# Layernorm, graph convolution and routed experts: moving the first step's statistics, and loading a tile's numbers as four instead of three

## The edit

Two things are changed.

First, the load of `W` has a semaphore of its own (`gnn_loaded`). VectorE's first operations, which centre `W`, wait for that one alone; the bn_stats of the first step follow them, ahead of the wait for the other small loads, and the aggregation with the inputs of the power (`scale_inputs(0)`) comes right after the scaling by gamma, beta and b.

Second, `numbers` for a tile reads all four columns of its row of `given` (16 bytes) in place of the first three. The fourth is not used; GpSimd clears the table once.

```diff
-        SMALL_LOADS = 8 * 16
+        SMALL_LOADS = 7 * 16
...
-                r, lo, hi = numbers(given[q:q + 1, n, 0:3], PADROW)
+                r, lo, hi, _ = numbers(given[q:q + 1, n, :], PADROW)
...
+            nc.gpsimd.memset(given[:, :, :], 0).then_inc(given_zeroed, 1)
...
-            act.dma_start(W_sb[:, :], W).then_inc(small_loaded, 16)
+            act.dma_start(W_sb[:, :], W).then_inc(gnn_loaded, 16)
...
                 if n >= 1:
                     dve.wait_ge(given_ready, n)
+                else:
+                    dve.wait_ge(given_zeroed, 1)
...
-            dve.wait_ge(small_loaded, SMALL_LOADS)
+            dve.wait_ge(gnn_loaded, 16)
             nc.vector.reduce_sum(W_mean[:, :], W_sb[:, :], AX.X).then_inc(mean_ready, 1)
...
             nc.vector.tensor_scalar(centre[:, :], ident[:, :], -1.0 / P, None, ALU.add).then_inc(centre_ready, 1)
+            stats(0, 0)
+            stats(0, 1)
             dve.wait_ge(cols_ps, 1)
...
             dve.wait_ge(consts_ready, 1)
+            dve.wait_ge(small_loaded, SMALL_LOADS)
             nc.vector.tensor_scalar(gWr[:, :], Wr_sb[:, :], gamma_col, None, ALU.mult)
...
             nc.vector.tensor_scalar(b_wide[:, :], ones_f[:, :], b_col, None, ALU.mult).then_inc(scaled_ready, 1)
+            scale_inputs(0)
             dve.wait_ge(wrc_ps, 1)
...
             nc.vector.tensor_copy(V[:, ZC:UC - 1], H[0][:, 0:E]).then_inc(wrc_ready, 1)
-            stats(0, 0)
-            stats(0, 1)
-            scale_inputs(0)
             dve.wait_ge(fold_ps, 1)
```

More of the change, by code:

```diff
@@ L256, in b2_of @@
             return b2_bf[:, lo:hi + 1:hi - lo, :]
-        small_loaded, alpha_loaded, b2_loaded = sem("small_loaded"), sem("alpha_loaded"), sem("b2_loaded")
+        small_loaded, gnn_loaded, alpha_loaded, b2_loaded = sem("small_loaded"), sem("gnn_loaded"), sem("alpha_loaded"), sem("b2_loaded")
         w1_loaded, w2_loaded = sem("w1_loaded"), sem("w2_loaded")
@@ L289, in build @@
         taken_ready, taken_n_ready, done_ready = sem("taken_ready"), sem("taken_n_ready"), sem("done_ready")
-        given_ready = sem("given_ready")
+        given_ready, given_zeroed = sem("given_ready"), sem("given_zeroed")
         pads_sent = [sem(f"pads_sent{b}") for b in range(2)]
```

## The computation

```python
# graph layer, on xn = layernorm(x)
deg = adj.sum(-1); deg = where(deg != 0, deg, 1)
a = deg[:, :, None] ** -0.5 * adj * deg[:, None, :] ** -0.5 + max(alpha, 1e-10) * eye
x = x + einsum('bnf,pf->bnp', a @ xn, W) + b

# routed experts, on xn = layernorm(layernorm(x) without an affine part) * gamma + beta
w, e = softmax(top_2(xn @ Wr + br))
x = x + sum over the two experts e of  w_e * (gelu(xn @ W1[e] + b1[e]) @ W2[e] + b2[e])
```

## Baseline

| what | value |
| --- | --- |
| time, median of 3 runs (lowest to highest) | 563.39 us (561.5 to 565.04) |
| profiled execution: time, span | 566.2 us, 564.5 us |
| TensorE matmuls busy over the span | 486.2 us (86%) |
| VectorE, ScalarE, GpSimd busy | 376.7, 388.6, 360.8 us |
| TensorE busy in 100 to 180 us | 67.61 of 80 us, granted clock 0.89, DMA engines 0.77 busy |
| TensorE busy in 180 to 260 us | 74.50 of 80 us, granted clock 0.98, DMA engines 0.95 busy |
| TensorE busy in 260 to 340 us | 76.92 of 80 us, granted clock 0.98, DMA engines 0.86 busy |
| TensorE busy in 340 to 420 us | 68.13 of 80 us, granted clock 0.96, DMA engines 0.89 busy |
| TensorE busy in 420 to 490 us | 67.76 of 70 us, granted clock 0.98, DMA engines 0.82 busy |
| TensorE busy in 490 to 540 us | 50.00 of 50 us, granted clock 1.00, DMA engines 0.62 busy |

### Profiler output for the unedited kernel

One profiled execution on the slowest core, in us unless ns is written; L12 is line 12 of the kernel. 1 busy time (PEld: TensorE's weight loads), 2 busy tenths in 40 slices (PEclk: granted clock), 3 DMA queues, 4 the chain that ended last, 5 costly groups with the idle time before them and its releaser, 6 DMA issues. The chain is left out here.

```text
span 564.5 us, 16018 instructions
## 1 busy us (share of the span) xinstructions
PE 486.2 (86%) x3834; PEld 455.3 (81%) x3834; DVE 376.7 (67%) x1912; ACT 388.6 (69%) x1635; POOL 360.8 (64%) x379
## 2 busy tenths in 40 slices
PE   5787767588899899989899999986979999999990
PEld 4655655478799799989899998875978999999980
DVE  2658888976899789887899988666333444444440
ACT  2667777558698778878698987654555666676660
POOL 0704888854878788878878787777743444444441
PEclk9677787869899999999899999989998999999996
DMA  8919433187999899899997969797998787977400
GB/s 230 233 52 243 141 116 114 44 246 232 310 280 317 272 304 320 244 319 283 311 291 254 306 195 305 232 319 233 288 294 264 224 237 215 284 234 232 119 3 7
DMA packets 113060, 129.07 MB, mean 229 GB/s; under 512 B 15730, under 2 KB 75537, under 8 KB 112968
## 3 DMA queue, kind: packets, MB, share of 16 engines
q1 hardware_dynamic: 103120, 110.30, 66.6%
q0 software_dynamic: 9088, 17.60, 8.7%
q10 hardware_dynamic: 760, 0.15, 0.1%
HBM read 105.97 MB, written 23.84 MB: 230 GB/s over the span
## 5 line engine op out<-in xcount | busy, mean ns | idle before, releaser
L446 POOL DMA_INDIRECT out_dram<-o,xj x156 | 154.1, 988 | 103.6 <-DVE o L885 74.0
L605 ACT ACTIVATE h<-H,wj 128x128 f32<-128x128 f32 x512 | 146.5, 371 | 52.6 <-PE H L1059 51.6
L438 POOL DMA_INDIRECT pair_lists<-x1e,row_no x128 | 125.1, 977 | 56.6 <-issue 31.3
L1059 PE MATMUL H<-xjT,wj 128*128 128x128 f32 x1024 | 140.0, 281 | 0.0
L1081 PE MATMUL Y<-wj,h 128*128 128x128 f32 x1024 | 139.4, 280 | 0.0
L1059 PEld LDWEIGHTS H<-xjT,wj 128*128 128x128 f32 x1024 | 129.2, 198 | 0.0
L1081 PEld LDWEIGHTS Y<-wj,h 128*128 128x128 f32 x1024 | 128.6, 197 | 0.6
L882 DVE SCALAR_TENSOR_TENSOR o_part<-Y,xj 128x128 f32<-128x128 f32 x156 | 54.4, 349 | 92.9 <-PE Y L1081 74.4
L571 ACT ACTIVATE squares<-x1e 128x128 f32<-128x128 f32 x128 | 50.6, 403 | 36.2 <-DVE x1e L733 36.0
L896 DVE TENSOR_SCALAR xs_j<-xj 128x128 f32<-128x128 f32 x156 | 46.1, 296 | 37.7 <-DMA xj<-pair_lists 37.7
L1019 PE MATMUL UB<-V,xT 128*128 128x146 f32 x256 | 49.7, 321 | 12.9 <-ACT xT L536 12.3
(11 more groups left out here) (148 smaller groups left out, 770.1 us busy)
## 6 DMA issues: line engine op xcount, KB each, us to landing
wj<-w_table SPq DMA_DIRECT2D x256, 289.0 KB
xj<-pair_lists SPq DMA_DIRECT2D x156, 70.0 KB
xt<-in_x_dram SPq DMA_DIRECT2D x32, 256.0 KB, 5.4
at<-in_adj_dram SPq DMA_DIRECT2D x32, 256.0 KB, 5.7
out_dram<-o,xj POOLq DMA_INDIRECT x156
pair_lists<-x1e,row_no POOLq DMA_INDIRECT x128
pair_lists<-pad_rows SPq DMA_DIRECT2D x29, 70.0 KB, 3.3
W_raw<-in_L_ffn_W_dram SPq DMA_DIRECT2D x1, 1024.0 KB, 8.3
```

Source lines behind the costliest of these rows:

```text
L438: nc.gpsimd.indirect_dma_start(out=lists[:, :], out_offset=bass.IndirectOffsetOnAxis(ap=row_no[:, p, t:t + 1], axis=0), in_=x1e[:, p, t, : ...
L446: nc.gpsimd.indirect_dma_start(out=out_rows, out_offset=bass.IndirectOffsetOnAxis(ap=xj[:, j % NX, TOK:TOK + 1].bitcast(U32), axis=0), in_ ...
L605: last = nc.scalar.activation(h[:, j % 2, i, c, :], H[j % 2][:, n * P:(n + 1) * P], ACT.Gelu, bias=b1_of(j, i, c))
L1059: last = nc.tensor.matmul(H[j % 2][:, n * P:(n + 1) * P], w1_of(j, i, c), xjT[:, j % 2, :], start=True, stop=True)
```

## A guess before measuring

TensorE was taken as the limit over most of the span, with SyncE's feed ending some waits. Gains of 3 us in steps, 3 after and 1.2 at the start, about 7 us, gave 556.5 us, range 550 to 563.

## Timing with the edit

The edit saved 1.4% of the run time.

The changed kernel took 555.01 us (median of four runs, 554.27 to 555.67), against 562.44 us for the kernel before in the same comparison. The ratio is 0.9864, with a 95% interval from 0.9832 to 0.9896: 7.4 us faster. Measured once more on another occasion, the ratio was 0.9863 (0.983 to 0.9897).

What follows compares the result with a forecast made beforehand.

Steps and rivals of the forecast that it cites:

- The forecast's size for the saving: SyncE's issue of tile rows: 0.4 us less for every tile, a pace of about 1.9 us in place of 2.32.
- The term for the steps with graph work: Bursts of eight tiles: a step gains 0.4 to 0.8 us, TensorE keeps perhaps half; nine steps give some 3 us.
- The term for the end: Between 340 and 430 us, where little graph work is left, consecutive late tiles add up: 3 us more gained.
- The term for the start: First scaled projection: power some 2.8 us earlier, projection becomes last at about 17.35 us, not 18.63; 1.2 us gained.
- The way to slower: Closer weight loads delay rows: 0.3 us more at each of 25 late tiles, about 570 us; chance of slower 0.05.

## Looking back

### Why the prediction was right, and which of its terms were not

The forecast was 556.5 us, 7 us less than before, from three terms: 3 us from the bursts of tiles in the steps with graph work, 3 us after them, and 1.2 us at the start. The time came out at 555.01 us, 7.4 us less, and inside the range. The direction and the saving for a tile were right. That the sum came out so close is in part luck: of the three terms, the first came out at about half of its size, and the other two at somewhat more than was forecast.

**The main cause is SyncE's pace.** SyncE loads a tile's numbers and issues its loads one tile after another, and in the trace of before no wait is recorded between the issues of a burst. The load of the numbers is one instruction for a tile; it took 692 ns with three numbers and 303 ns with four (medians of 128), and the time from tile to tile fell from 2.32 to 1.94 us. With the four-number load alone the kernel took 559.48 us against 563.74 us, 4.1 us less by the ratio of the comparison. With the whole change, but two four-number loads for each tile, the pace was 2.28 us and the kernel stood at a ratio of 0.9925 to the kernel before in place of 0.9863: about 3.5 us of the gain were gone with the pace alone. The forecast's size for the saving, 0.4 us a tile, read off the gap of 0.52 us that four-number loads for the pad rows already showed in the trace of before, was right (0.38 us measured).

**The term for the steps with graph work was wrong in its place.** It said that each burst gains 0.4 to 0.8 us, of which TensorE keeps half, nine times over. GpSimd raises the statistics to a power once per step, and its powers mark the steps. In the seven steps between the ninth and the sixteenth power, the traces of four kernels with the short pace took 176.8 us on average and those of four with the long one 176.3 us: nothing was gained there. Nor did VectorE wait less for rows there: 8.9 us before and 10.2 us after. A burst starts when the scatters have filled the step's lists, and SyncE handed the saved time back as waiting for them: 22.3 us in these steps before and 38.5 us after, where 56 tiles at 0.38 us save 21 us. The forecast took the late tiles of its steps from VectorE's wait for rows over the whole span, 37.7 us, of which only 8.9 us lie in these seven steps and 21.2 us after the last power. What sets the step's period of 25.1 to 25.4 us was not isolated. About 1.5 us came instead from the first two bursts, where the tile jobs begin (42.6 us from the seventh to the ninth power at the long pace, 41.1 us at the short one).

**The term for the end was right in kind, and about right in size.** After the graph work a tile follows directly on a tile, and there the feed is on the path. From the last power to the last output scatter it was 220.0 us on average at the long pace and 216.2 us at the short one, so some 3.8 us where 3 were forecast; TensorE's idle time in that stretch fell by as much, from 15.9 to 12.1 us on average. VectorE's wait for rows there fell from 21.2 us before to 10.9 us after. With the short load only for the tiles of the last four steps, the kernel took 561.24 us against 563.74 us: 2.4 us less, of the 4.1 us with all tiles, though the intervals of the two overlap. At the short pace SyncE meets another limit there: in after it waited three times, 2.3 us together, for TensorE to be done with a weight buffer; the trace of before shows no such wait.

**The term for the start was too small in its mechanism.** The forecast moved only the power and let the projection start at 15.98 us as before, which gave 1.2 us. In the traces the first scaled projection came 2.0 us earlier on average (18.86 us in three traces with the old order, 16.86 us in five with the new). The chain of small weights also moved: `W` was centred from 5.53 us on, not from 9.40, and TensorE's first transpose waited for the landing of the small loads alone. Counted from that landing, which itself moves by about 1 us from trace to trace, the first scaled projection came after 9.2 us before and after 7.0 us with the change. With W's own semaphore alone it came at 17.77 us, in place of 18.63; the earlier statistics and power then shorten what follows the transpose from 8.3 to 7.0 us.

What of this reaches the end is less sure. The seventh power came at 107.6 to 109.8 us in the five traces with the new order and at 110.2 to 110.7 us in the three with the old, 2.1 us earlier on average. But the new start alone took 560.99 us against 563.74 us, a ratio of 0.9975 with an interval from 0.9948 to 1.0002, while the two measured parts together (0.9975 times 0.9928, 0.9903) give less than the 0.9863 of the whole. The intervals allow for both a start of about 3 us and one of 1.4 us with parts that help each other.

**The way to slower did not happen.** It was that weight loads issued closer together, into DMA engines 0.95 busy, delay the rows behind them. VectorE's waits for rows fell from 37.7 to 27.8 us over the span, and the DMA engines were not busier between 180 and 260 us (0.90 after).

**The granted clock does not explain it.** Over the span it was 0.918 before and 0.933 after; but it was 0.939 with the new start alone and 0.945 with two loads a tile, and those profiled executions were slower than after (558.63 and 559.23 us against 555.11 us).

### What to carry to other kernels

When one engine issues all loads, read its pace from its own queue: if the starts of its issues are evenly spaced with no wait recorded between them, the engine itself is the limit, and what lies in the gap between the issues may be the part to shorten. Here it was a register load of 692 ns.

A wait that is summed over the whole span does not say where it lies. Read it by stretch before multiplying a saving by the number of steps: here most of the wait, and of the gain, lay where the items follow one another with nothing between, and in the steps before that the engine that became faster only waited longer for its start signal.

An experiment that adds a cost must be seen in the trace to have added it; a second reading that nothing used was simply not there.

### What was not expected of the hardware

SyncE takes longer to load three numbers than to load four. With three, the load instruction of a tile took 692 ns in the median (665 at least); with four it took 303 ns, and the fourteen four-number loads for the pad rows and the partly filled tiles took 306 ns in the trace of before already. It is one instruction in either case, 128 for the 128 tiles. Why three are slower is not known from these runs.

A second four-number load lengthened a tile by 0.34 us (1.94 to 2.28 us), which is the time of that one instruction (303 ns, 256 of them in that trace). The Trainium skill, in "DMA: Bandwidth & Descriptors", section "Latency and other measured facts", gives a floor of about 600 ns for a `tensor_load`, amortized by unrolling four times. The trace's `TENSOR_LOAD` of three numbers lies above that floor; the one of four numbers lies at half of it, so for this load from an on-chip table the measurement differs.
